# Four changes of stage in a fused image-restoration kernel: constants, loads and one store put in another order

## The diff under test

Four places:

1. Setup to stage A: the store of `l3d` leaves the end of the setup and is issued in stage A behind the first four loads and the constants; the tile `d` lives through both stages. The two constants that the first matmuls of stage A need (`first`, `others`) are issued first and have a semaphore of their own.
2. End of the horizontal recursion: of the last block of columns, VectorE adds the second pair of images (GpSimd did both pairs) and takes the four plain sums (ScalarE did these and the sums of squares).
3. Start of layer 2: the three constants of the first weights come first, then the load of block 0, then the ten other constants; block 1 is loaded from ScalarE's queue; the left columns of block 0 are copied ahead of the shift of block 1; a memset of `left` is gone; the weights of the four images are made over two pairs of banks.
4. Start of layer 3: the load of `d` from `l3d`, one transfer ahead of all others, becomes three, one for each third of the channels, behind the first load of pixels; the first band waits for each third before it convolves with it.

The diff; "..." stands for lines left out.

```diff
@@ -287,7 +287,7 @@
         mw = sb("mw", [128, TAPS, C6])
-        d = sb("d", [128, C3, PPOS])
+        d = S["d"]
         zeros = sb("zeros", [C2, (PH3 - H - 1) * PW])
@@ -309,8 +309,7 @@
                 sp.wait_ge(out[k], (GROUPS + 1 - k) // 2)
-            sp.dma_start(D["l3d"], d[:]).then_inc(stored, 16)
-            sp.wait_ge(stored, 48)
+            sp.wait_ge(stored, 32)
@@ -460,6 +459,7 @@
         consts, cleared, w_done, w_out, w_ready = (sem(n) for n in ("consts", "cleared", "w_done", "w_out", "w_ready"))
+        taps_in = sem("taps_in")
         loaded = [sem(f"loaded{k}") for k in range(BUF)]
@@ -477,9 +477,11 @@
         def _(sp):
-            cs = ((first, "l0_first"), (others, "l0_others"), (diag, "k_diag"), (sel, "k_sel0"), (e1, "k_e1a"), (e2, "k_e2a"),
-                  (wqk, "l0_wqk"), (proj, "l0_proj"), (temp, "l0_temp"), (xc, "x_cols"), (xk, "x_corners"))
-            assert len(cs) == 11
+            cs = ((diag, "k_diag"), (sel, "k_sel0"), (e1, "k_e1a"), (e2, "k_e2a"), (wqk, "l0_wqk"), (proj, "l0_proj"),
+                  (temp, "l0_temp"), (xc, "x_cols"), (xk, "x_corners"))
+            assert len(cs) == 9
+            sp.dma_start(first[:], D["l0_first"]).then_inc(taps_in, 16)
+            sp.dma_start(others[:], D["l0_others"]).then_inc(taps_in, 16)
@@ -488,14 +490,16 @@
                     sp.dma_start(dst[:], D[src]).then_inc(consts, 16)
+            sp.dma_start(D["l3d"], S["d"][:]).then_inc(S["d_stored"], 16)
             with sp.Fori(1, B * PASSES) as i:
...
                     load(i * BUF + k, k)
+            sp.wait_ge(S["d_stored"], 16)
...
         def _(pe):
-            pe.wait_ge(consts, 16 * 11)
+            pe.wait_ge(taps_in, 32)
             for c in range(CHUNKS):
@@ -503,6 +507,7 @@
             pe.wait_ge(cleared, 2)
+            pe.wait_ge(consts, 16 * 9)
@@ -658,7 +663,7 @@
             dve.wait_ge(w_ready, 1)
-            dve.wait_ge(consts, 16 * 11)
+            dve.wait_ge(consts, 16 * 9)
             gn = S["gn"]
@@ -1293,7 +1298,7 @@
         unused = ctx.enter_context(nc.psum_tensor("l1h_unused", [128, V * WB], F32))
-        sums, counted = sb("sums", [C2, 2, B, WBLK]), sem("counted")
+        sums, counted, summed = sb("sums", [C2, 2, B, WBLK]), sem("counted"), sem("summed")
         norm = {n: sb(n, shape) for n, shape in (("sel", [128, 128]), ("mom", [C2, 2, B]), ("ch", [128, 2, B]),
@@ -1436,7 +1441,11 @@
                     for t, square in enumerate((ACT.Copy, ACT.Square)):
-                        if t or i or c < WBLK - 1:
+                        if c == 0 and t == 0:
+                            continue
+                        if c == 0:
+                            act.wait_ge(counted, 2 * B * (WBLK - 1) + i)
+                        elif t or i or c < WBLK - 1:
                             act.wait_ge(counted, 2 * (B * (WBLK - 1 - c) + i) + t)
@@ -1450,6 +1459,8 @@
                         pool.wait_ge(z_loaded[c % 2], 64 * ((WBLK - 1 - c) // 2 + 1))
+                    if k == 0 and g == 1:
+                        continue
                     pool.wait_ge(state[g], left_step(k * BATCH))
@@ -1508,7 +1519,17 @@
                         in1=y, op0=ALU.add, op1=ALU.add).then_inc(state[g], 1)
-            dve.wait_ge(counted, 2 * B * WBLK)
+            dve.wait_ge(z_loaded[0], 64 * (WBLK // 2))
+            dve.wait_ge(state[1], STEPS)
+            images = slice(GI, B)
+            nc.vector.tensor_tensor(in_block(Y, left_slot(0), images)[:, :, :, 0:BATCH],
+                                    in_block(Z, 0, images)[:, :, :, 0:BATCH], batch(1, 0), ALU.add).then_inc(added[1], 1)
+            for i in range(B):
+                dve.wait_ge(added[i // GI], 2 * WBLK)
+                last = nc.vector.tensor_reduce(sums[:, 0, i, 0:1], Y[:, left_slot(0), i], AX.X, ALU.add)
+            last.then_inc(summed, 1)
+            dve.wait_ge(summed, 1)
+            dve.wait_ge(counted, 2 * B * (WBLK - 1) + B)
             nc.vector.tensor_reduce(norm["mom"][:], sums[:], AX.X, ALU.add).then_inc(mom_ready, 1)
@@ -1573,6 +1594,7 @@
             sem(n) for n in ("consts", "cleared", "zeroed", "lb_ready", "w_psum", "w_ready"))
+        hidden_in = sem("hidden_in")
         scaled, masked, counting, mixed, halved = (sem(n) for n in ("scaled", "masked", "counting", "mixed", "halved"))
@@ -1599,6 +1621,16 @@
             return lag <= p < TOTAL + lag
+
+        def load_block(eng, n):
+
+            b, blk, k = n // NBLK, n % NBLK, n % NR
+            tile = raw[HI:HI + C, k, :].rearrange("p (r w) -> p r w", w=PW)[:, :, 0:W]
+            for s, first in ((1, 0), (0, 1)):
+                src = D["x2"][b:b + 1, :, s, :, bass.ds(blk * RP + first, RP + 1), :]
+                for v in range(RP + 1):
+                    eng.dma_start(tile[:, 2 * v + 1 - s, :].rearrange("p (n x) -> p n x", x=WB),
+                                  src.rearrange("a n c v x -> (a c) n v x")[:, :, v, :]).then_inc(loaded[k], 16)
@@ -1652,35 +1684,34 @@
         def _(sp):
-            cs = ((win, "l2_w"), (dwa, "l2_dwa"), (dwb, "l2_dwb"), (sign, "k_sign"), (bdw, "l2_bdw"), (e1, "k_e1i"), (e2, "k_e2i"),
+            cs = ((dwa, "l2_dwa"), (dwb, "l2_dwb"), (sign, "k_sign"), (bdw, "l2_bdw"),
                   (a, "k_a"), (cinv, "k_c"), (gb, "l2_gb"), (bout, "l2_bout"), (norm["sel"], "k_sel3"))
-            assert len(cs) == 12
-            for dst, src in cs:
-                sp.dma_start(dst[:], D[src]).then_inc(consts, 16)
-            sp.dma_start(wout[:, 0, :], D["l2_wout"]).then_inc(consts, 16)
+            assert len(cs) == 9
+            for dst, src in ((e1, "k_e1i"), (e2, "k_e2i"), (win, "l2_w")):
+                sp.dma_start(dst[:], D[src]).then_inc(hidden_in, 16)
+
+            def other_consts():
+                for dst, src in cs:
+                    sp.dma_start(dst[:], D[src]).then_inc(consts, 16)
+                sp.dma_start(wout[:, 0, :], D["l2_wout"]).then_inc(consts, 16)
             sp.wait_ge(cleared, 1)
-            sp.wait_ge(zeroed, 2)
             for k in range(2):
...
-                b, blk, k = n // NBLK, n % NBLK, n % NR
                 if n >= NR:
...
                     sp.wait_ge(left_in[(n - NR) % 2], 128 + 128 * ((n - NR) // 2))
-                tile = raw[HI:HI + C, k, :].rearrange("p (r w) -> p r w", w=PW)[:, :, 0:W]
-                for s, first in ((1, 0), (0, 1)):
-                    src = D["x2"][b:b + 1, :, s, :, bass.ds(blk * RP + first, RP + 1), :]
-                    for v in range(RP + 1):
-                        sp.dma_start(tile[:, 2 * v + 1 - s, :].rearrange("p (n x) -> p n x", x=WB),
-                                     src.rearrange("a n c v x -> (a c) n v x")[:, :, v, :]).then_inc(loaded[k], 16)
+                load_block(sp, n)
...
                 k = n % NR
+                if n < 2:
+                    sp.wait_ge(zeroed, 2)
                 sp.wait_ge(loaded[k], 160 + 160 * (n // NR))
@@ -1722,11 +1753,11 @@
-            for n in range(2):
-                load(n)
-            for n in range(2):
-                shift_columns(n)
+            load(0)
+            other_consts()
+            shift_columns(0)
             copy_left(0)
+            shift_columns(1)
             load(2)
@@ -1749,10 +1780,11 @@
             for b in range(B):
-                if b > 0:
-                    pe.wait_ge(w_ready, b)
-                nc.tensor.matmul(m0[:, 0:OUTC], lb[:, b, 0:128], win[:], start=True, stop=True)
-                nc.tensor.matmul(m1[:, 0:OUTC], lb[:, b, 128:256], win[:], start=True, stop=True).then_inc(w_psum, 1)
+                if b > 1:
+                    pe.wait_ge(w_ready, b - 1)
+                nc.tensor.matmul((m0, m2)[b % 2][:, 0:OUTC], lb[:, b, 0:128], win[:], start=True, stop=True)
+                nc.tensor.matmul((m1, m3)[b % 2][:, 0:OUTC], lb[:, b, 128:256], win[:], start=True, stop=True)\
+                    .then_inc(w_psum, 1)
             pe.wait_ge(w_ready, B)
@@ -1847,6 +1879,7 @@
             act.wait_ge(cleared, 1)
+            load_block(act, 1)
@@ -1917,11 +1950,10 @@
             nc.vector.memset(tile[:, :, 0, 0:1], 0.0)
-            nc.vector.memset(left[:], 0.0)
             nc.vector.memset(eps[:], GROUP_EPS).then_inc(cleared, 1)
...
                 dve.sem_inc(s, n)
-            dve.wait_ge(consts, 16 * 13)
+            dve.wait_ge(hidden_in, 48)
             for b in range(B):
@@ -1930,6 +1962,7 @@
             last.then_inc(lb_ready, 1)
+            dve.wait_ge(consts, 16 * 10)
             nc.vector.tensor_tensor(ga[:, 0, :], dwa[:, 0, :], dwa[:, 2, :], ALU.add).then_inc(halved, 1)
@@ -1946,8 +1979,8 @@
                 for i, factor in enumerate((dwa[:, 0, :], ga[:, 1, :], ga[:, 2, :], dwa[:, 2, :])):
-                    nc.vector.tensor_tensor(wa[:, b, i, :], m0[:, 0:OUTC], factor, ALU.mult)
-                nc.vector.tensor_tensor(wb[:, b, :], m1[:, 0:OUTC], gl[:], ALU.mult).then_inc(masked, 1)
```

(21 more changed lines are left out.)

## The program it belongs to

```python
def conv1x1_dw(x, w, dw):
    # 1x1 convolution, then a 3x3 depthwise one
    ...
def layer0(x):
    # channel attention: q, k, v = conv1x1_dw(x); 48 x 48 scores over all pixels
    attn = softmax(einsum('bhcn,bhdn->bhcd', l2n(q), l2n(k)) * temperature)
    return conv1x1(einsum('bhcd,bhdn->bhcn', attn, v), proj_w)
def layer1(x):
    # four recursions: nxt = inp + conv1d(carry, w, 5 taps) + b
    # down and up over the lines, then right and left over the columns
    ...
def layer2(x):
    q, k, v = split(conv1x1_dw(x), 3)
    out = irfft2(rfft2(q patches of 8 x 8) * rfft2(k patches))
    return conv1x1(v * layer_norm_over_channels(out), w_out)
def layer3(x):
    # 1x1 convolution, fixed mask on the rfft2 of each 8 x 8 patch, 3x3 depthwise
    y = dw3x3(irfft2(rfft2(conv1x1(x) patches) * fft_mask), w_dw)
    x1, x2 = split(y, 2)
    return conv1x1(gelu(x1) * x2, w_out)

x = x + layer0(gn(x)); x = x + layer1(gn(x))
x = x + layer2(gn(x)); x = x + layer3(gn(x))
```

## The kernel as it stood

| | us |
|---|---|
| time, median of 3 runs (12506.76 to 12510.23) | 12508.55 |
| the profiled execution: its own time | 12507.56 |
| its span in the profile | 12505.6 |
| TensorE matmuls busy (97% of the span) | 12072.8 |
| VectorE busy (62%) | 7735.3 |
| ScalarE busy (45%) | 5641.1 |
| GpSimd busy (40%) | 5004.8 |

### Its profile

The page is one execution under the profiler, slowest core; times in us unless marked ns, Lnnn a source line. Parts: engine busy times, 40 slices in busy tenths (PEclk is TensorE's granted clock), DMA queues, the critical chain, the costliest instruction groups (busy, mean ns, idle before and its releaser), DMA issues. The chain is left out here.

```text
span 12505.6 us, 389985 instructions
## 1 busy us (share of the span) xinstructions
PE 12072.8 (97%) x160850; PEld 8642.2 (69%) x160850; DVE 7735.3 (62%) x17489; ACT 5641.1 (45%) x11866; POOL 5004.8 (40%) x4365
## 2 busy tenths in 40 slices
PE   7999999899989999899999999999998999999999
PEld 6877544499977777455555555555556888888887
DVE  0000355444435544688888888888886777777777
ACT  0000111143433343455555555555555777777777
POOL 0000222212420055566666666666663444444444
PEclk9999999999999999899999999999999999999999
DMA  4333465695985587766666666666662222222222
GB/s 127 135 132 131 128 160 153 146 180 89 167 158 157 142 228 196 97 89 87 89 87 88 88 88 90 87 89 87 89 86 67 57 56 55 56 56 55 55 55 54
DMA packets 2289255, 1323.28 MB, mean 106 GB/s; under 512 B 1876052, under 2 KB 2199131, under 8 KB 2202223
## 3 DMA queue, kind: packets, MB, share of 16 engines
q1 hardware_dynamic: 2020748, 1201.29, 49.6%
q10 hardware_dynamic: 267232, 104.65, 3.5%
HBM read 648.82 MB, written 450.45 MB: 88 GB/s over the span
## 5 line engine op out<-in xcount | busy, mean ns | idle before, releaser
L1771 PE MATMUL l_m<-l_wa,l_pix 128*128 128x288 f32 x8192 | 2211.6, 413 | 13.9 <-DMA l_left<-k_rim_dram 13.9
L1771 PEld LDWEIGHTS l_m<-l_wa,l_pix 128*128 128x128 f32 x8192 | 1475.9, 190 | 699.6 <-issue 376.5
L1627 POOL TENSOR_TENSOR l_qkv<-l_qkv,l_copies 128x576 f32<-128x576 f32 x1024 | 1437.2, 1404 | 634.0 <-DVE l_qkv L1963 632.2
L1617 POOL TENSOR_TENSOR l_pix<-l_raw 128x516 f32<-128x516 f32 x1024 | 1216.3, 1188 | 1043.0 <-DVE l_t L2000 1018.1
L1473 PE MATMUL l1h_ps<-l1h_ring,l1h_w 96*96 96x256 f32 x6120 | 1327.0, 379 | 64.3 <-ACT l1h_ring L1421 60.6
L1473 PEld LDWEIGHTS l1h_ps<-l1h_ring,l1h_w 96*96 96x96 f32 x6120 | 999.1, 163 | 392.0 <-issue 60.9
L2281 PEld LDWEIGHTS l_e<-k_ident,l_turn 128*112 128x112 f32 x9900 | 1067.4, 133 | 173.3 <-issue 111.6
L2281 PE MATMUL l_e<-k_ident,l_turn 128*112 128x128 f32 x9900 | 1156.8, 275 | 11.7 <-ACT l_turn L2364 3.6
L2364 ACT ACTIVATE l_spread<-l_e 112x512 f32<-112x512 f32 (+1 forms) x1584 | 871.9, 569 | 514.1 <-PE l_e L2281 501.9
L1506 DVE SCALAR_TENSOR_TENSOR l1h_ring<-l1h_ps,l1h_bias,l1h_columns 96x256 f32<-96x256 f32 x1020 | 671.2, 658 | 677.2 <-PE l1h_ps L1473 671.5
L512 PE MATMUL l0a_rows<-l0a_x 128*49 128x245 f32 x8144 | 1042.8, 371 | 0.0
(11 more groups left out here) (268 smaller groups left out, 22893.8 us busy)
## 6 DMA issues: line engine op xcount, KB each, us to landing
l0a_x<-x_px_dram SPq DMA_DIRECT2D x128, 1176.0 KB, 5.1
l0b_x<-x_in_dram SPq DMA_DIRECT2D x128, 493.8 KB
l_raw<-l_raw SPq DMA_DIRECT2D x128, 483.6 KB, 7.3
l_raw<-x_dram SPq DMA_DIRECT2D x1280, 48.0 KB, 3.7
l_x<-x3p_dram SPq DMA_DIRECT2D x132, 384.0 KB
l_out<-x_dram SPq DMA_DIRECT2D x528, 96.0 KB
out_dram<-l_out SPq DMA_DIRECT2D x132, 384.0 KB
x_dram<-l0b_out ACTq DMA_DIRECT2D x256, 193.5 KB, 3.1
```

Of the source, the lines that this page charges most:

```text
L1617: nc.gpsimd.tensor_tensor(pix[:, n % 2, i, half * HALF:(half + 1) * HALF].rearrange("p (r w) -> p r w", w=PW), in0, in1, op).then_inc(pix_ ...
L1627: nc.gpsimd.tensor_tensor(q, q, copies[:, g % 2, 1:2, :].broadcast_to([128, 2, OUTC]), ALU.add)\
L1771: last = nc.tensor.matmul(bank[i][:, 0:OUTC], pix[:, k, i, first:first + 128], wa[:, b, i, :], start=True, stop=(i in (1, 2)))
```

## On the chip

Run time stayed within half a per cent, down by 0.46%.

The kernel after takes 12456.87 us (median of 5 runs, 12446.16 to 12463.20) against 12508.55 us before (median of 5 runs, 12505.50 to 12510.23): ratio 0.9954, 95% interval 0.9943 to 0.9965. It is 51.7 us faster; 69.5 us were forecast. The profiled execution of the kernel after is the slowest of its five runs (12463.2 us, span 12461.3 us), 44.3 us shorter in the span than the one before.

What follows compares the result with a forecast made beforehand. TensorE was taken to bound the kernel and to stand still at changes of stage; 29 + 7.5 + 13.5 + 19.5 = 69.5 us less gave 12439 us. Predicted: 12440 us, range 12426 to 12464, 0.96 for faster by over 0.2%.

Steps and rivals of the forecast that it cites:

- four terms: Whole kernel: 29 us setup to stage A, 7.5 end of horizontal recursion, 13.5 layer 2, 19.5 layer 3; sum 69.5 us.
- the store overlaps stage A, and the taps run ahead of the constants, 29 us: Setup to stage A: the store's 18.4 us overlap, tap matmuls (9.6 us) run under remaining constants; first line 29 us earlier.
- the loads of stage A had room for the store: Stage A: the store of l3d fits into the slack of the loads; no separate size given.
- layer 3 starts 19.5 us earlier without the load ahead of it: Start of layer 3: load of d to first matmul about 4 us instead of 23.5, each third landing before its convolution.
- the end of the horizontal recursion is 7.5 us shorter: Additions to norm, 22 us before: GpSimd's two additions become one, ScalarE's eight passes four beside VectorE's four; 7.5 us less.
- layer 2 starts 13.5 us sooner, the weights being complete after 29 us and ending last: First issue to first filter, 42.5 us before: left columns some 15 us earlier, weights last at about 29 us; 13.5 less.
- The forecast's way to the other side: Store and second queue starve first loads, moved tiles slow recursions or stage A by a per cent; near 12540 us; slower: 0.01.

## Afterwards

### Why the forecast had the right sign and was 18 us too large

The main cause of the gain is that two transfers of l3d, the matrix of layer 3 (7200 KB), no longer stand alone on the path. Before, the setup ended with its store, 18.4 us to landing, and layer 3 began with its load, ahead of constants that TensorE needed, 23.5 us from the first issue to the first matmul. After, nobody waits for the store, and the first matmul of layer 3 comes 2.9 us after the first issue. With these two places changed alone (the earlier taps of stage A included) the kernel gained 44.6 us of the 51.7; with only the store put back into the otherwise changed kernel, 34.4 us were left, 17 less. The load alone wasn't put back in any run; its share, about 20 us, is read from the traces. Some 14 us more come from issuing the two constants of the first matmuls of stage A, the taps, ahead of the others.

The forecast added four terms to 69.5 us, and 51.7 us were measured. Stage A and layer 3 came out larger than forecast by 3.3 and 2.2 us, the end of the recursion and the start of layer 2 smaller by 3.6 and 10.8 us, and two stretches whose work was hardly changed lost 16 us in the profiled execution. That the time, 12456.87 us, still lay in the forecast range of 12426 to 12464 us is in part luck: 5.5 us too little in two terms stood against 14.4 us too much in the two others.

- *The forecast: the store overlaps stage A, and the taps run ahead of the constants, 29 us.* Right, a little small: from the setup's last matmul to the first line of stage A it went from 50.7 to 18.4 us, 32.3 us. Some 18 are the store, some 14 the order of the constants. The last constant landed 17 us after the stage began, not 19. The forecast that the loads of stage A had room for the store held: from the first to the last matmul of the row sums its lines took 1155.9 us instead of 1156.5.
- *The forecast: layer 3 starts 19.5 us earlier without the load ahead of it.* Right: the first matmul came 2.9 us after the first issue instead of 23.5, 20.6 us, and the thirds had landed 8, 17 and 19 us before their convolutions began. Of this the first convolution gave back 3 us: from its first matmul to the first transposition it is 10.9 us instead of 7.8, and the lists of waits of the first 60 us show 5.4 us of idling ahead of its matmuls that no other engine ended, instead of 2.5. The same stretch took 10.2 to 11.3 us in five other traces with the load in thirds and 7.4 us in a sixth. What TensorE lacked there were, as the traces have it, its own instructions: its waits of over 0.5 us that no engine ended are 175 in the eight traces, and 167 of them ended 1.1 to 1.8 us after a packet of 16 KB had ended on the queue that carries instructions. In the first convolution such a packet began 3.2 us after the first matmul in the kernel before, 6.3 us after it in the kernel after, and 3.4 us after it in the trace with 7.4 us. Where the stretch was long, the last third had been issued 3.8 to 4.8 us before the packet began, in the short one 0.3 us before. That the instructions came late because the third's packets were ahead of them is likely, but no run shows it.
- *The forecast: the end of the horizontal recursion is 7.5 us shorter.* Too large: 3.9 us, from 21.2 to 17.3 us between VectorE's last step and the norm. The step that failed took the two additions, one moved from GpSimd to VectorE, to run beside each other at no cost. VectorE's took 7.87 us beside GpSimd's 5.51 us, and 3.81 us in a run where it waited for GpSimd's to end; the norm came just 0.3 us later there. The page "GPSIMD Engine Reference" of the Trainium skill, section "Specifications", says that GpSimd shares its SBUF interfaces with VectorE and that instructions of VectorE with two SBUF inputs contend for them; the addition is of that kind and the trace agrees: 4.2 us of overlap cost 4.1 us. ScalarE's halved work was ready 4.3 us ahead of VectorE's sums, so the path ran through VectorE's addition and its four sums (8.9 us).
- *The forecast: layer 2 starts 13.5 us sooner, the weights being complete after 29 us and ending last.* This is the step that failed most: the first filter came 38.9 us after the first issue instead of 42.5, 3.6 us sooner, and the start of the stage came 0.9 us later after VectorE's last instruction (2.0 instead of 1.1 us), as SyncE then waited 7.7 us for the last store of the recursion. The right thing was named, the weights, but the other constants come behind block 0 on SyncE's queue, and the second queue made block 0 slow. With ScalarE's queue loading block 1 beside it, block 0 was issued in 11.7 us; with ScalarE's queue held back until the constants had landed, in 5.9 us, and the first filter came after 31.8 us. Over the whole layer this gained nothing: block 1 was then late, and from the recursion's last step to the last filter of layer 2 it took 4434.3 us either way. One queue had issued both blocks in 14.2 us before, and two queues side by side needed 12.6 us: the second queue bought 1.6 us for the pair and took 6 us from the block that was needed first. These transfers are 48 KB in pieces of 64 bytes, and the DMA share of the stretch is above 1 for either (1.70 and 1.46), which speaks for the DMA engines behind the queues, not the issue, as what sets the pace. The page "DMA: Bandwidth & Descriptors", section "Issuing engines are not separate DMA queues", of the Trainium skill says that issuing from several engines at once only saves the issuing time of the sequencer. The trace agrees, with 1.6 us for the pair. Putting the constants first cured the weights (complete after 24.2 us) but not the first filter (36.7 us), since block 0 and its left columns were then last.
- *Not in the forecast: a clock that falls at other moments.* The four forecast terms, with the values the trace gives, are 60.6 us, and the two fastest of the five runs were 62 us below the kernel before (12446.2 and 12446.5 us against 12508.6). The profiled one lost 7.9 us at the end of stage A, whose instructions there are the same: its small matmuls ran at a granted clock of 0.50, 1.2 GHz, after TensorE had waited twice for about 2 us (1.9 and 2.3). The kernel before waited as long twice in the same place, and its clock was back at 0.87 to 0.99 for those matmuls. In eight traces this stretch took 31.4 to 31.6 us four times, with a granted clock of 0.92 to 1.00 over 12 us of the mixing, and 38.8 to 39.4 us four times, with 0.50 there. With small matmuls put into those waits the clock stayed at 1.00 and the stretch took 31.4 us. The traces show how each of these executions fell, not what decides between the two. Of the five runs of the kernel after only the slowest was profiled, so how the others fell isn't known.
- *The forecast's way to the other side: the store and the second queue starve the first loads, and the moved tiles slow stage A or the recursions by a per cent, more than is saved, which ends near 12540 us.* The lines of stage A became 0.6 us shorter, and the stretch to the last step of the horizontal recursion 1.9 us. The reckoning was off as well: a per cent of these two stretches (1158 and 3640 us) is 48 us, less than the 69.5 us forecast as saved. Of the starving only that of block 0 of layer 2 came true.
- *Layer 3, and what is left open.* From the first channels to the end the profiled run after lost 8.2 us in layer 3. Three of them are the first convolution. Another 2.7 us lie behind the last band: from there to the end it took 68.1 us at a granted clock of 0.52 over the last 21 us, instead of 65.4 us at 0.72. In the eight traces this end took 65.2 to 65.4 us three times, at 0.70 to 0.72, and 68.1 to 68.3 us five times, at 0.51 to 0.52. The bands, the first convolution among them, take 2937 to 2955 us in the seven traces with the load in thirds and 2949.4 in the kernel before. Waits of over 0.5 us for instructions, as above, are 12.8 to 18.9 us of this; why the bands differ by as much as 17 us wasn't tried.

### What to carry to other kernels

A transfer of some megabytes that only a later stage needs shouldn't end a stage or begin one; here its store and its load were worth about 18 and 20 us of pure waiting, while the store beside the loads of stage A cost nothing, and the load in thirds was followed by 3 us of waiting in the first convolution. Ahead of putting loads on a second queue, look at the DMA share of the stretch: here, where it was above 1, the second queue took from the first. Issuing alone what is needed first brought the first filter 7 us sooner, but not the last, as the next block was then late; look at both. And when the work of a serial end is split between VectorE and GpSimd, reckon with two-input additions as one after the other, as they were here.

### What the runs showed of the hardware that I had not expected

- A two-input addition of VectorE over 96 x 2048 floats took 3.81 us alone and 7.87 us when GpSimd was 1.3 us into a 5.51 us addition of the same size; GpSimd's time didn't change (5.52 us alone). The share was not half and half: of the 4.2 us of overlap VectorE lost 4.1.
- Issuing ten transfers of 48 KB took 5.88 us on one queue and 11.70 us beside another queue that issued ten of the same kind.
- The same 30 us of small dependent matmuls ran at a granted clock of 0.92 to 1.00 in four traces and of 0.50 in four, some 7.3 to 7.9 us apart; with 28 small matmuls of no use in its waits the clock stayed at 1.00 in the one trace taken.
- TensorE's waits of over 0.5 us that no engine ended, 19 to 26 in each trace and 18 to 26 us in all, nearly all (167 of 175) ended 1.1 to 1.8 us after a 16 KB packet on the queue of instructions: TensorE had run out of instructions there, by this coincidence in time.
